# Larger column groups in the last stage, a split last pair, and masks on another engine

### What does this kernel compute?

```python
x = x + _L0_cond_ref(x, log_dt, C, log_A_real, A_imag, D, length1)
x = x + _L1_cond_ref(x, session_ids, channel_counts, length2, W_sess, b_sess, W2, b2)

# _L0_cond_ref(u, ...):
K = _get_kernel(log_dt, C, log_A_real, A_imag, Lq)           # (channel, 1024)
y = jnp.fft.irfft(jnp.fft.rfft(u, n=n) * jnp.fft.rfft(K, n=n)[None], n=n)[..., :Lq]
y = y + u * D[:, None]
return y * mask[:, None, :]                                   # t < length1[b]

# _L1_cond_ref(x, ...):
W = W_sess[session_ids]; b = b_sess[session_ids]
h = jax.nn.gelu(jnp.einsum('bct,bch->bht', x * cmask, W) + b[:, :, None], approximate=False)
out = jnp.einsum('bht,hs->bst', h, W2) + b2[None, :, None]
return out * tmask[:, None, :]                                # t < length2[b]
```

### Which lines change?

In the setup, 8 and 4 products whose result is not read are placed before and after the second kernels and the last early transpose, in place of one; the loads of the fourth x pair are issued after the first kernel store. The scratch of the setup shares memory with the Toeplitz ring, z with the x ring, and four of the eight row buffers with `wl`. In the last channel pair the upper half of the columns (`low = middle`) is finished first, in another PSUM tile, and moved while the rest is multiplied; only two channels are moved directly. In the last stage a unit is 256 columns and a group five units (the first and last have four), cut where a pair ends into pieces of 512 or 256. POOL makes all masks (uint8) and picks weights two pairs at a time in the blocks 2 to 5 of the first stage.

```diff
-STEPS = 2 * PAIRS
-DIRECT = C - 4
+MIDDLE = C - 4
+DIRECT = C - 2
+UNIT = 256
+FIVE = 5
+CRING = 2 * PG
...
-        hid = wf[:, 4:8].rearrange("p k (b t) -> p k b t", b=2)
-        tmask = sb("tmask", [P, 2, HALF], F16)
-        z = sb("z", [P, ZRING, T])
+        hid = wf[:, 3:8].rearrange("p k t -> p (k t)").rearrange("p (g b t) -> p g b t", g=2, b=2)
+        z = xin[:, XRING - ZRING:].rearrange("p s h m t -> p s (h m t)")
+        tmask = sb("tmask", [P, PAIRS, T], U8)
...
+        def xc_of(q):
+            n = q % CRING
+            return xc[:, n, :] if n < PG else wl[:, n - PG, :].bitcast(F32)
+
+        early = [(q, n) for h in range(2) for q in range(2) for n in range(2 * h, 2 * h + 2)]
+        units = early + [(q, n) for q in range(2, PAIRS) for n in range(4)]
+        counts = [4] + [FIVE] * ((len(units) - 8) // FIVE) + [4]
...
+                free, at = [0, 1], 0
+                own = []
+                for q, u, wide in runs:
+                    slot = free.pop(0) if wide == 2 or 2 in [m.slot for m in own] else 2
+                    own.append(Piece(q, u * UNIT, wide * UNIT, g, slot, at))
+                    at += wide * UNIT
+                made += own if g == 1 else sorted(own, key=lambda p: p.slot != 2)
...
+        def hid_bank(n, b):
+            p = pieces[n]
+            if p.slot < 2:
+                return ps_y[:, 2 * p.slot + b, 0:p.width]
+            return ps_k[:, b, b * UNIT:(b + 1) * UNIT]
+
+        def out_bank(n):
+            p = pieces[n]
+            return ps_t[:, p.slot, 0:p.width] if p.slot < 2 else ps_k[:, 1, 0:UNIT]
...
         def finish_last(queue, g):
             for h in range(2):
+                queue.wait_ge(y_half, 1 + h)
+                for n in range(2):
+                    move_part(queue, C - 2 + h, g, n, first_part, direct_rows)
+            for n in range(XRING):
+                queue.wait_ge(y_stored[n], stores_of(n, DIRECT // 2))
+            load_rows(queue, g, slice(MIDDLE, DIRECT), late_rows)
+            for h in range(2):
                 queue.wait_ge(y_done, C - 1 + h)
-                move_part(queue, C - 2 + h, g, 0)
-                if h == 0:
-                    move_part(queue, C - 2 + h, g, 1)
+                for n in range(2):
+                    move_part(queue, C - 2 + h, g, n, rest_part, direct_rest)
                 store_part(queue, PAIRS - 1, h, g)
...
             load_first_x(1)
-            load_first_x(3)
             sp.wait_ge(k_pad, 16)
             store_kernels(0)
+            load_first_x(3)
...
+            for b in range(2):
+                load_rows(sp, b, slice(DIRECT, C), last_rows, slice(2, PG))
...
+            def time_mask(q):
+                nc.gpsimd.tensor_scalar(tmask[:, q, :], row_t[:], cols[:, q, 3:4], None, ALU.is_lt).then_inc(tmask_done, 1)
...
-                    if i == BODIES - 1:
-                        for n in range(2 * k, 2 * k + 2):
-                            pick_weights(i - 1 + n // PG, n % PG)
-                    elif i > 0:
-                        pick_weights(i - 1, k)
+                    if 2 <= i < 6:
+                        for q in range(8 * (i - 2) + 2 * k, 8 * (i - 2) + 2 * k + 2):
+                            pick_weights(q // PG, q % PG)
+                            time_mask(q)
...
+            def idle_products(count):
+                for _ in range(count):
+                    nc.tensor.matmul(ps_k[:, 1, 0:P], ident[:], ident[:], start=True, stop=True)
             for k in range(1, HELD - 1):
                 transpose_x(0, k)
+            idle_products(8)
             kernels(1)
             pe.wait_ge(xf_done, 1)
             transpose_x(0, HELD - 1)
-            nc.tensor.matmul(ps_k[:, 1, 0:2 * P], ident[:], xf[:, 0, 0, 0:2 * P], start=True, stop=True)
+            idle_products(4)
...
+                if i * PG + k == PAIRS - 1:
+                    middle = DUOS // 2
+                    for h in range(2):
+                        pe.wait_ge(wl_done, C - 1 + h)
+                        duo_product(h, 0, middle)
+                    for h in range(2):
+                        negative(h, middle)
+                    for h in range(2):
+                        for c in range(1, CH - 2 * middle - 1):
+                            last = duo_product(h, c, middle)
+                        last.then_inc(half_conv, 1)
+                    for h in range(2):
+                        for c in range(SPLIT):
+                            duo_product(h, c, 0, middle)
+                        negative(h, 0, middle)
+                        for c in range(SPLIT, CH - 1):
+                            last = duo_product(h, c)
+                        last.then_inc(conv_done, 1)
+                    return
...
-            pe.wait_ge(xl_done, PAIRS)
-            for _ in range(3):
-                nc.tensor.matmul(ps_o[:, 0, :], ident[:], xf[:, 0, 0, :], start=True, stop=True)
-            pe.wait_ge(y_done, C)
+            pe.wait_ge(y_done, C - 2)
...
+            for n in groups[0]:
+                hidden(n)
+            for g, group in enumerate(groups):
+                if g + 1 < len(groups):
+                    for n in groups[g + 1]:
+                        hidden(n)
+                for n in group:
+                    outputs(n)
```

More of the change, by code:

```diff
@@ L1 @@
 import math
+from collections import namedtuple
 from contextlib import ExitStack
@@ L10 @@
 F16 = mybir.dt.float16
+U8 = mybir.dt.uint8
 ALU = mybir.AluOpType
@@ L86, in build_program @@
         ones = sb("ones", [P, P])
-        duo_i = sb("duo_i", [P, DUOS, P], I32)
         chan_i = sb("chan_i", [P, 1], I32)
@@ L95, in build_program @@
         bs = sb("bs", [SESS, HID])
-        la = sb("la", [C, N])
-        ai = sb("ai", [C, N])
-        ccs = sb("ccs", [C, N, 2])
         ld = sb("ld", [C, 1])
@@ L102, in build_program @@
         tiny = sb("tiny", [C, 4])
-        terms = sb("terms", [C, 14])
         dt_c = sb("dt_c", [C, 1])
-        small = sb("small", [C, 18, N])
-        stack = sb("stack", [C, 4, P])
         zrow = sb("zrow", [C, P])
@@ L129, in build_program @@
         xl = sb("xl", [P, 2, 2, CH * B], F32R)
+        early_w = wf[:, 4:6].rearrange("p k t -> p (k t)")
+        small = early_w[0:C, 0:18 * N].rearrange("c (k n) -> c k n", n=N)
+        stack = early_w[0:C, 18 * N:18 * N + 4 * P].rearrange("c (q p) -> c q p", q=4)
+        la, ai = (early_w[0:C, 18 * N + 4 * P + n * N:18 * N + 4 * P + (n + 1) * N] for n in range(2))
+        terms = early_w[0:C, 22 * N + 4 * P:22 * N + 4 * P + 14]
+        ccs = early_w[0:C, 20 * N + 4 * P:22 * N + 4 * P].rearrange("c (n v) -> c n v", v=2)
         xf = sb("xf", [P, 2, 2, CH * B])
         xc = sb("xc", [P, PG, T])
-        hid = wf[:, 4:8].rearrange("p k (b t) -> p k b t", b=2)
-        tmask = sb("tmask", [P, 2, HALF], F16)
-        z = sb("z", [P, ZRING, T])
+        hid = wf[:, 3:8].rearrange("p k t -> p (k t)").rearrange("p (g b t) -> p g b t", g=2, b=2)
+        z = xin[:, XRING - ZRING:].rearrange("p s h m t -> p s (h m t)")
+        tmask = sb("tmask", [P, PAIRS, T], U8)
         def xf_of(q):
@@ L144, in build_program @@
         row_i = xc[:, PG - 1, :].bitcast(I32)
+        duo_i = xc[:, PG - 2, 0:DUOS * P].bitcast(I32).rearrange("p (m t) -> p m t", m=DUOS)
         ps_t = ctx.enter_context(nc.psum_tensor("ps_t", [P, 2, 512], F32))
@@ new lines, in build_program, with pieces_of_groups @@
+        counts = [4] + [FIVE] * ((len(units) - 8) // FIVE) + [4]
+        assert sum(counts) == len(units)
+        Piece = namedtuple("Piece", "q start width group slot at")
+        def pieces_of_groups():
+            made, first = [], 0
+            for g, count in enumerate(counts):
+                runs = []
+                for n, (q, u) in enumerate(units[first:first + count]):
+                    joins = runs and runs[-1] == (q, u - 1, 1) and not (g == len(counts) - 1 and n == count - 1)
+                    if joins:
+                        runs[-1] = (q, u - 1, 2)
+                    else:
+                        runs.append((q, u, 1))
+                first += count
+                free, at = [0, 1], 0
[5 more added lines that the diff above has]
+                made += own if g == 1 else sorted(own, key=lambda p: p.slot != 2)
+            return made
@@ new lines, in build_program, with ends_of, before_in_slot, before_group @@
+        pieces = pieces_of_groups()
+        COUNT = len(pieces)
+        def ends_of(q):
+            return 1 + max(n for n, p in enumerate(pieces) if p.q == q)
+        def before_in_slot(n):
+            return max((m + 1 for m in range(n) if pieces[m].slot == pieces[n].slot), default=0)
+        def before_group(g):
+            return sum(p.group < g for p in pieces)
+        def columns(n):
+            return slice(pieces[n].start, pieces[n].start + pieces[n].width)
+        def hid_bank(n, b):
[3 more added lines that the diff above has]
+            return ps_k[:, b, b * UNIT:(b + 1) * UNIT]
```

(203 more changed lines are left out.)

3 lines of the change are left out of this document (removed).

### What does the profiler show before the change?

The page is one execution under the profiler, slowest core; times in us unless marked ns, Lnnn a source line. Parts: engine busy times, 40 slices in busy tenths (PEclk is TensorE's granted clock), DMA queues, the critical chain, the costliest instruction groups (busy, mean ns, idle before and its releaser), DMA issues.

```text
span 409.2 us, 6631 instructions
## 1 busy us (share of the span) xinstructions
PE 388.9 (95%) x2178; PEld 256.6 (63%) x2178; DVE 310.4 (76%) x580; ACT 237.7 (58%) x328; POOL 127.3 (31%) x163
## 2 busy tenths in 40 slices
PE   2599999999999999999999999998999999999994
PEld 1478778878887887888788878873323333233331
DVE  6898769797877977877878876452777777877876
ACT  5965653755656647537556543533576666666562
POOL 6301001032112012011101201231567667666665
PEclk9989999999999999999999999999999999999999
DMA  5588969879889789899897897936489999999984
GB/s 113 165 255 272 299 205 319 269 194 345 231 238 327 218 253 307 227 287 270 235 321 236 224 339 214 291 70 167 129 291 263 274 292 271 267 288 285 276 285 175
DMA packets 94288, 102.13 MB, mean 250 GB/s; under 512 B 9142, under 2 KB 78014, under 8 KB 94254
## 3 DMA queue, kind: packets, MB, share of 16 engines
q1 hardware_dynamic: 61694, 85.55, 70.2%
q10 hardware_dynamic: 32560, 16.16, 14.4%
HBM read 67.77 MB, written 33.85 MB: 248 GB/s over the span
## 4 chain that ended last, share of the span: by engine, by line
PE 85%; ACT 4%; ACTq 3%; DMA 3%; DVE 2%; issue 2%; DVEq 0%
PE ps_y L933 34%; PE ps_y L1010 15%; PE ps_t L1018 14%; PE ps_y L930 7%; PE ps_y L939 7%; PE ps_t L875 6%; DMA xin<-in_x 2%; ACTq L493 1%; ACTq L235 1%; PE ps_k L882 1%; ACT L503 1%; DMA xc<-xin 1%; ACT L515 1%; DVE z L856 1%; ACT mag L515 1%
## 5 line engine op out<-in xcount | busy, mean ns | idle before, releaser
L933 PE MATMUL ps_y<-wh,xh 128*128 128x384 f32 (+2 forms) x320 | 110.1, 344 | 0.0
L605 ACT ACTIVATE wf<-ps_y,cols 128x512 f32<-128x512 f32 x128 | 77.6, 688 | 54.1 <-PE ps_y L1010 54.0
L933 PE MATMUL ps_y<-wl,xh 128*128 128x384 f32 (+2 forms) x320 | 104.8, 327 | 0.0
L933 PE MATMUL ps_y<-wh,xl 128*128 128x384 f32 (+2 forms) x320 | 104.4, 326 | 0.0
L482 POOL TENSOR_TENSOR z<-z,xc 128x512 f32<-128x512 f32 x63 | 80.0, 1270 | 45.0 <-DVE z L856 44.9
L520 ACT COPY xf<-ps_t 128x1024 f32<-128x1024 f32 x28 | 28.5, 1017 | 96.4 <-PE ps_t L875 96.4
L457 POOL TENSOR_TENSOR wb<-ws,cols 64x128 f32<-64x128 f32 x64 | 30.9, 482 | 154.8 <-DVE xin L785 104.7
L856 DVE SCALAR_TENSOR_TENSOR z<-ps_t,b_col,tmask 128x512 f32<-128x512 f32 x64 | 47.7, 747 | 31.7 <-PE ps_t L1018 31.7
L781 DVE TENSOR_TENSOR wl<-wf,wh 128x896 fp32r<-128x896 f32 x62 | 68.8, 1116 | 1.9 <-ACT wh L551 1.5
L742 DVE TENSOR_TENSOR xl<-xf,xh 128x1024 fp32r<-128x1024 f32 x30 | 37.0, 1234 | 38.4 <-ACT xh L529 38.0
L1010 PE MATMUL ps_y<-xc,wb 64*128 64x512 f32 x256 | 63.9, 615 | 1.7 <-DMA xc<-xin 1.0
(11 more groups left out here) (147 smaller groups left out, 319.2 us busy)
## 6 DMA issues: line engine op xcount, KB each, us to landing
wf<-kr SPq DMA_DIRECT2D x31, 1024.0 KB, 8.4
xcd<-xin SPq DMA_DIRECT2D x126, 128.0 KB, 5.9
out<-z SPq DMA_DIRECT2D x31, 512.0 KB, 5.3
xc<-xcd SPq DMA_DIRECT2D x30, 512.0 KB, 4.3
xin<-in_x ACTq DMA_DIRECT2D x116, 128.0 KB, 5.8
xin<-in_x SPq DMA_DIRECT2D x12, 128.0 KB, 3.1
wf<-kr SPq DMA_DIRECT2D x4, 256.0 KB, 4.4
ws<-in_L_cond_W_sess SPq DMA_DIRECT2D x2, 256.0 KB, 4.2
```

The lines of the kernel that those rows point to most:

```text
L605: nc.scalar.activation(hid[:, k % 4, b, :], ps_h[:, k % 2, b, :], ACT.Gelu, bias=cols[:, k // 2, b:b + 1]).then_inc(hid_done, 1)
L933: last = nc.tensor.matmul(dst, v[:, xs, h, cols], lags(w, (2 * k + h) % 4, c, duos), start=(c == 0 and t == 0), stop=False)
```

### What were the times without the change?

| what | value |
| --- | --- |
| time, median of 3 runs | 410.45 us (410.17 to 410.87) |
| profiled execution | 410.99 us, its span 409.2 us |
| TensorE busy | 388.9 us, 95% of the span |
| VectorE, ScalarE, POOL busy | 310.4, 237.7, 127.3 us |
| 36 to 290 us | TensorE busy 251.61, VectorE 189.78, POOL 37.70 of 254 us |
| 310 to 400 us | TensorE busy 89.84 of 90 us, DMA engines 93% busy, 278 GB/s |
| weight loads inside a group of the last stage | 0.43 us apart (350.95, 351.38 us) |
| TensorE's granted clock, 20 to 28 us | 0.79, and 1.00 from 28 us |
| VectorE's masks in the last stage (L844) | 64 of 751 ns |
| POOL's additions (L482) | 63 of 1270 ns |

### What was expected?

The prediction took TensorE to set the time where the change acts most. Gains of 2.1 (groups), 0.6 (turn of stages) and 1.3 us (end) sum to 4.0 off 410.45: 406.4 us, range 403.8 to 409.3.

### What happened to the run time?

The kernel now needs 5.5% more time.

The kernel became slower: 433.57 us (432.93 to 434.93, 4 runs) against 410.57 us for the kernel before in the same runs, a ratio of 1.0554 with a 95% interval of 1.0526 to 1.0582. The profiled execution has a span of 433.1 us against 409.2 us.

What follows compares the result with a forecast made beforehand.

Steps and rivals of the forecast that it cites:

- the one on the masks: First stage: VectorE's masks go to POOL, and TensorE waits for neither engine there; no time of its own in the sum.
- the rival, contention: From the follow-up on decay arguments: masks on POOL slow other engines, above all VectorE; time stays at 425 us or above.
- The turn of the stages: Between convolution and last stage: outputs start 1.0 us sooner, less 0.4 us for the split convolution; 0.6 us gained.
- The rows for the first hidden products: Turn of stages: moving half the last pair early lets four units start near 278.4 us; hidden products started at 281.42.
- its way to slower: Clock falls in turn gaps (2 us), setup loses 1.2 us, DMA holds pairs at 3.79 us: 412 us; chance slower 0.07.
- The groups of 1280 columns: Last stage: 26 groups of 32 remain, six fewer of both turns between hidden and output products, 2.1 us gained.
- The end: End of the kernel: about 0.9 us off the last z and addition, 0.4 us off TensorE's last wait; 1.3 us.
- VectorE's last two steps: End of the kernel: last z and last addition halve in width; of 0.70 and 1.20 us, about 0.9 us goes.
- The setup: Idle products may give back 1.0 us by the clock; fourth x pair's loads cost about 1.2 us issue; counted zero.

### Why was the prediction wrong?

**The step that failed** was the one on the masks: that VectorE's masks can go to POOL in the first stage because TensorE waits for neither engine there. POOL's step was never added up. It holds two masks of 3.2 us and four weight picks of 0.6 us with idle time of 0.4 us each (25.4 over 64): the decay arguments, one in each four steps, start at 140.93, 184.70 and 227.12 us, so a step of POOL takes about 10.8 us (86.2 over 8), where a step of the convolution takes 8.0 (71.91 to 263.84 us of the kernel before hold 24). POOL falls behind by nearly 3 us a step and cannot catch up, and the one thing in its order that others need in this stage, the decay argument, is late. ScalarE stands at it for 21.6 us, and its copies and loads of x come only after it. The trace of the kernel before had the rows for it: POOL's addition of 512 columns took 1270 ns, 2.5 ns a column, which gives an estimate of 2.5 us for a mask of 1024. Two of those are 5.1 us, and four picks, of 0.50 us each with about as much idle time (24.0 us busy and 24.2 us idle behind issue or another pick, over 48 picks), are 4.0: an estimate of 9.1 us, more than 8.0.

**The main cause of the 23 us**, then, is POOL's queue in the first stage delaying the decay arguments. Two runs show it from either side. With one mask made instead of 32 the kernel took 413.66 us, 19.9 less. With all masks left on POOL and only the decay arguments moved to VectorE it took 414.13 us, 19.4 less, though POOL stayed busy 124.94 us of 150. That also settles the rival, contention: VectorE was 11.3 us busier in those 150 us with the masks on POOL (2.0 of them the arguments), and TensorE did not wait for it. Without the delay the change still gained nothing: the ratios of these two times to the kernel before in the same runs are 1.0074 and 1.0082, and the paragraphs below say where that comes from.

The Trainium skill, in "GPSIMD Engine Reference", section 3.1, measures about 2.6 cycles an element for POOL's elementwise work with two inputs; at its 1.2 GHz that is an estimate of 2.2 us for 1024 columns. The trace is above it, with 2.84 us for the shortest mask and 3.21 for the mean, though a mask reads one tensor. The Trainium skill, in "SBUF — State Buffer", section "SBUF: two separate sides", says that a POOL instruction and a VectorE instruction with two SBUF inputs exclude each other from a shared pair of ports for a whole instruction where POOL reads SBUF; the trace is in line with it, the split of x on VectorE took 1.24 us with one mask and 1.44 with all.

**The turn of the stages**, forecast 0.6 us shorter, became longer. With the decay arguments on VectorE, so without the delay, the last channel pair took 9.1 us instead of 7.3, where 0.4 more was forecast; products of 128 columns, of which it has twelve, come 0.11 us apart where 256 columns take 0.12. The rows for the first hidden products, forecast near 278.4, came at 283.4 us: ScalarE's queue issues the late load behind four moves, at 278.5, and it lands 4.9 us later. And in that gap the clock fell. The gap itself, 3.5 us, is as long as in the kernel before, but the three products without use that filled most of it there are taken out by the change; from the first hidden product to the first outputs it took 7.2 us where it had taken 4.8, although only one more piece of 256 columns (0.43 us) is done between. The forecast had this fall only in its way to slower, at 2 us, and left it out of its sum; filling the gap with fourteen products of 128 columns kept the clock at 1.00 and gave back 2.3 us in the trace and 1.6 us in the time.

**The groups of 1280 columns** did what was forecast: 4.65 us for five units is 0.93 us a unit against 0.947, 2.1 us over 120 units. In the kernel with the arguments on VectorE, first outputs to last product took 115.7 us against 118.3, with one hidden unit (0.43 us) done earlier.

**The end**, forecast 1.3 us shorter, became 1.2 to 1.3 us longer: from the last product to the end of the span 6.0 us (427.11 to 433.1) against 4.7. VectorE's last two steps are shorter by 0.5 us and not by 0.9, since half the columns do not take half the time: the last z took 0.48 us where one of 512 columns took 0.75 (the 1.40 us of two, which the forecast halved, holds an overlap), the last addition 0.97 instead of 1.20. And the pieces of the last groups reach POOL faster than it adds (1.25 us for 512 columns), and its four additions in a row end at 429.99 us. No run took this apart.

**The setup**, counted as zero, cost 1.4 us (a step of the convolution that had started at 71.91 us starts at 73.31), and 0.6 to 1.5 at the same step in the profiled executions without POOL's delay. The clock gave back 0.8 us (fifteen products in 2.71 instead of 3.51 us, at a granted clock of 1.00 instead of 0.79 from 20 to 28 us), and the first weights, issued at 17.74 instead of 16.52 us behind the fourth x pair, came later: the first product waits for them until 23.68.

Put together for the kernel with the arguments on VectorE, in us of span against before: 0.4 ahead of the last pair, 1.8 in it, 2.4 to the first outputs, 2.7 less to the last product, 1.2 more at the end: 3.1, where the spans differ by 3.2. What stays open is a group early in the last stage that takes 6.2 instead of 4.65 us (a 0.86 us wait that the chain calls issue); no run tried it.

### What carries over to other kernels?

Before work is moved to an idle engine, add up that engine's step from its own rows and compare it with the step of the engine that sets the time: over it, the engine falls further behind at every step, however low its busy share was before (37.70 of 254 us here). Then look for what in its order others wait for, and put that ahead of the bulk work or on another engine. A move that makes the last transfer earlier helps only if the load behind it is also issued earlier. A gap on TensorE can cost the clock as well as the gap, so products that only fill such a gap are not taken out without a look at the clock behind it.

### What did the runs show of the hardware?

POOL needed 2.84 to 4.61 us for a compare of 128x1024 half-precision values into bytes, 2.8 ns a column at the least, where its addition of two fp32 tensors took 2.5 (1.27 us for 512). With POOL busy 83% of the time instead of 32%, VectorE's work in 150 us, the three moved arguments left out, took 9.3 us or 8% longer. TensorE, after a wait of 3.5 us, ran at 0.50 of its clock, the 1.2 GHz level, from 283 until past 289 us although it was busy again from 283.62; sixteen products of 512 columns took 6.77 us, and with the clock held at 1.00, waits for the gelus included, they were done about 4.8 us after they began (284.20 to 288.97).
